# Ranking of neighbours and weight splits moved to the head, layer 1 and the last stage rewritten in a four-layer graph network

## The edit

`stage_head` now also loads and ranks every row tile of the adjacency, and splits the three later weights, storing the halves. `stage_finish` keeps support and x1 on chip, loads its weight already split, and loads the first two panels of the adjacency product. `stage_layer1` follows without a decision in between, is unrolled, turns two tiles back and multiplies three back, adds the bias to x1 on GpSimd, and gathers the first two groups at its end. One verdict and one branch stand in the place of three flags. In `stage_near` the three weighed neighbours are summed and turned by TensorE (FP32 products with the identity, added up in PSUM), the bias is a first row pair of the output product, and elu is two passes on VectorE behind two on ScalarE. The slow form, which these inputs do not take, is behind the other branch.

```diff
-def stage_head(nc, m, x_view):
+def stage_head(nc, m, a, x_view):
...
+                def load_weight(i):
+                    sp.dma_start(raw_w.rearrange("p (c n) -> p c n", c=DC), late_weights[i]).then_inc(w_loaded, 16)
+
+                def store_weight(i):
+                    sp.wait_ge(w_low, i + 1)
+                    sp.dma_start(m.w16[i], split_w[:, :, :].rearrange("p a n -> p (a n)")).then_inc(w_stored, 16)
...
+                load_weight(0)
...
+                    if t < T:
+                        wait(sp, ranked, t - 1)
+                        sp.dma_start(adj_row[:, b], m.adj_rows[t]).then_inc(row_loaded[b], 16)
+                    if t - 2 in split_at:
+                        store_weight(split_at[t - 2])
+                        if split_at[t - 2] < 2:
...
+                def rank(t):
+                    b, eight = t % 2, slice(8 * t, 8 * t + 8)
+                    dve.wait_ge(row_loaded[b], 16 * (t // 2 + 1))
+                    dve.tensor_copy(row_head[:, :], adj_row[:, b, 0:1])
+                    dve.max(m.near_value[:, eight], adj_row[:, b])
+                    dve.drain()
+                    dve.max_index(m.near_index[:, eight], m.near_value[:, eight], adj_row[:, b]).then_inc(ranked, 1)
+
+                def low_weight(i):
+                    dve.wait_ge(w_high, i + 1)
+                    dve.scalar_tensor_tensor(out=split_w[:, 1], in0=raw_w[:, :], scalar=SW, in1=split_w[:, 0],
+                                             op0=ALU.mult, op1=ALU.subtract).then_inc(w_low, 1)
...
                         lows(t - 1)
+                    if t:
+                        rank(t - 1)
+                    if t - 1 in split_at:
+                        low_weight(split_at[t - 1])
                 lows(T - 1)
+                rank(T - 1)
...
+                    if t in split_at:
+                        i = split_at[t]
+                        act.wait_ge(w_loaded, 16 * (i + 1))
+                        wait(act, w_stored, 16 * i)
+                        act.activation(split_w[:, 0], raw_w[:, :], ACT.Copy, scale=SW).then_inc(w_high, 1)
...
+        x1, sup = m.x1s, m.sup
...
-                sp.dma_start(raw_w[:, :, :], a["L1_gnn_weight"].rearrange("(c p) n -> p c n", p=P)).then_inc(w_loaded, 16)
+                sp.dma_start(w[:, :].rearrange("p a c n -> p (a c n)"), m.w16[0]).then_inc(w_loaded, 16)
...
-                for t in range(T + 2):
-                    if t < T:
-                        sp.wait_ge(x1_made, t + 1)
-                        sp.dma_start(m.x1[t], x1[:, t % 4]).then_inc(x1_stored[t % 4], 16)
-                    if t + 3 < T:
-                        load(t + 3)
-                    if t > 1:
-                        sp.wait_ge(s_low, t - 1)
-                        sp.dma_start(m.nat[SUP][t - 2], sup_split[:, t % 2]).then_inc(s_stored[t % 2], 16)
-                for i in range(4):
-                    sp.wait_ge(x1_stored[i], 16 * (T // 4))
+                load(3)
                 for b in range(2):
-                    sp.wait_ge(s_stored[b], 16 * G)
+                    sp.dma_start(m.late_panel[:, b], m.panels[b]).then_inc(m.late_loaded[b], 16)
+                for t in range(4, T):
...
+                    dve.scalar_tensor_tensor(out=sup[:, t, 1], in0=ps_s[:, t % 2], scalar=SS / (SX * SW),
+                                             in1=sup[:, t, 0], op0=ALU.mult, op1=ALU.subtract).then_inc(s_low, 1)
...
-def stage_check(nc, m):
+def stage_layer1(nc, m, a):
...
+                for t in range(T - 2):
+                    sp.wait_ge(ready, t + 1)
+                    sp.dma_start(panel[:, t % 2], m.panels[t + 2]).then_inc(m.late_loaded[t % 2], 16)
+                sp.dma_start(m.tail_w[:, :].rearrange("p a c n -> p (a c n)"), m.w16[2]).then_inc(m.tail_loaded, 16)
...
+                for t in range(T + 3):
+                    if t < T:
+                        b = t % 2
+                        pe.wait_ge(m.late_loaded[b], 16 * (t // 2 + 1))
+                        wait(pe, x2_made, t - 1)
+                        pairs = [((panel[:, b, 0, j], panel[:, b, 1, j]), (sup[:, j, 0], sup[:, j, 1])) for j in range(T)]
+                        product(pe, ps_o[:, b], pairs).then_inc(ready, 1)
+                    turn(t - 2)
+                    sequence(t - 3)
+                pe.wait_ge(reduced, 1)
+                for i in range(3):
+                    last = pe.transpose(ps_f[0:1, P * i:P * i + P], worst[:, i:i + 1], m.ident32[:, :])
...
+                for t in range(T):
+                    add_support(t)
+                    weigh(t - 4)
+                    parts_of(0, t, 1.0, pow1, norm1)
+                    score(t - 4)
+                    add_norm(t)
+                    parts_of(1, t, SX, pow2, norm2)
...
+                dve.scalar_tensor_tensor(out=worst[:, 2:3], in0=extent[:, 1:2], scalar=-1.0, in1=extent[:, 0:1],
+                                         op0=ALU.mult, op1=ALU.max).then_inc(reduced, 1)
                 dve.wait_ge(spread, 1)
-                dve.tensor_scalar(m.redo[:, 0:1], worst[:, 1:2], 0.0, None, ALU.is_gt).then_inc(done, 1)
...
+                for b in range(2):
+                    pool.wait_ge(row_stored[b], 16 * G)
+                for g in range(2):
+                    gather(pool, m, g)
...
+def gather(pool, m, g):
+    for b in range(2):
+        for k in range(NEAR):
+            i = 8 * (2 * g + b) + k
+            pool.indirect_dma_start(m.tail_near[:, g % 2, b, k], None, m.table.rearrange("t p n -> (t p) n"),
+                                    bass.IndirectOffsetOnAxis(m.near_index[:, i:i + 1], 0)).then_inc(m.tail_gathered[g % 2], 16)
...
+                        pool.wait_ge(h_copied, 2 * g + b + 1)
+                        pool.tensor_tensor(turned[:, g % 2, b, 1].rearrange("p c n -> p (c n)"), hidden[:, b],
+                                           turned[:, g % 2, b, 0].rearrange("p c n -> p (c n)"), ALU.subtract).then_inc(h_low, 1)
+                    if g + 2 < G:
+                        gather(pool, m, g + 2)
...
+                def turn(g):
+                    for b in range(2):
+                        pe.wait_ge(weighed, 2 * g + b + 1)
+                        wait(pe, h_copied, 2 * g + b - 1)
+                        for c in range(DC):
+                            for k in range(K):
+                                last = pe.matmul(ps_h[:, b, c * P:(c + 1) * P], near[:, g % 2, b, k, c * P:(c + 1) * P], m.ident32[:, :],
+                                                 start=k == 0, stop=k == K - 1)
+                        last.then_inc(h_ready, 1)
...
+                def output(g):
+                    par = g % 2
+                    wait(pe, rz_made, g - 1)
+                    for b in range(2):
+                        pe.wait_ge(h_low, 2 * g + b + 1)
+                        pe.matmul(ps_z[:, par, b], level[0:LOW + 1, :], bias[0:LOW + 1, :], start=True, stop=False)
+                        pairs = [((turned[:, par, b, 0, c], turned[:, par, b, 1, c]), (w[:, 0, c], w[:, 1, c])) for c in range(DC)]
+                        last = product(pe, ps_z[:, par, b], pairs, start=False)
+                    last.then_inc(z_ready, 1)
...
+                        act.copy(turned[:, g % 2, b, 0].rearrange("p c n -> p (c n)"), ps_h[:, b]).then_inc(h_high, 1)
+                        wait(act, h_low, 2 * g + b - 1)
+                        act.wait_ge(h_high, 2 * g + b + 1)
+                        act.copy(hidden[:, b], ps_h[:, b]).then_inc(h_copied, 1)
...
+                    act.activation(ez[:, par], ps_z[:, par], ACT.Exp, scale=1.0 / (SS * SW)).then_inc(ez_made, 1)
+                    act.activation(rz[:, par], ps_z[:, par], ACT.Relu, scale=1.0 / (SS * SW)).then_inc(rz_made, 1)
...
+                    for b in range(2):
+                        rows = near[:, g % 2, b, :, 0:D].rearrange("p k (h d) -> p k h d", d=DH3)
+                        for k in range(K):
+                            last = dve.tensor_tensor(rows[:, k], rows[:, k], weight[:, b, k].unsqueeze(2).broadcast_to([P, HEADS3, DH3]), ALU.mult)
+                        last.then_inc(weighed, 1)
...
+                    dve.scalar_tensor_tensor(out=rz[:, par], in0=ez[:, par], scalar=1.0, in1=rz[:, par], op0=ALU.min, op1=ALU.add)
+                    dve.drain()
+                    dve.wait_ge(loaded[par], 16 * (g // 2 + 1))
+                    wait(dve, stored[par], 16 * (g // 2))
+                    dve.scalar_tensor_tensor(out=res[:, par], in0=rz[:, par], scalar=-1.0, in1=x3[:, par],
+                                             op0=ALU.add, op1=ALU.add).then_inc(res_made, 1)
...
-                stage_finish(nc, m, a, x_view)
-                stage_check(nc, m)
-                m.stage_done()
-            with nc.If(nc.values_load(m.redo[0:1, 0:1].bitcast(I32)) > 0):
+                with ExitStack() as tail:
```

(265 more changed lines are left out.)

181 lines of the change are left out of this document (151 added, 30 removed).

## What the kernel has to compute

```python
def L0(X, S):                                  # two steps
    R = (S + eye) / rowsum(S + eye); Xf = Xa = X; Z = 0
    for s in range(2):
        A = softmax of logits (Xa@W1@W2@(Xa@W3).T), only the largest that hold 0.9 of a row kept
        Xf, Xa = R @ Xf, A @ Xa;  Z = Z + Xf @ U1[s] + Xa @ U2[s]
    return layernorm(X + Z) * gamma + beta
def L1(x, adj): return adj @ (x @ weight) + bias
def L2(...):    # attention over masked pairs; the diagonal alone counts where aggregator_matrix < 1
def L3(x, adj): # 16 heads; scores + (1 - adj) * -65500, softmax over neighbours, @ W_out + b_out, elu
h = relu(layernorm(x)); x = x + L0(h, adj)     # then the same with L1, L2, L3
```

## The kernel as it stood

| | |
|---|---|
| profiled execution | 1892.49 us, span 1890.6 us |
| busy: TensorE, VectorE, ScalarE, GpSimd | 1434.7, 1211.5, 627.1, 538.3 us |
| head, 26.8 to 200 us | TensorE busy 123.83 us, granted clock 0.96 |
| first and second stage, 200 to 1281 us | TensorE busy 955.1 us |
| finishing stage, 1281 to 1404 us | TensorE busy 55.89 us, clock 0.78 |
| traffic | 237.92 MB, 126 GB/s on average |

### One profiled run, no edit

The page is one execution under the profiler, slowest core; times in us unless marked ns, Lnnn a source line. Parts: engine busy times, 40 slices in busy tenths (PEclk is TensorE's granted clock), DMA queues, the critical chain, the costliest instruction groups (busy, mean ns, idle before and its releaser), DMA issues. The chain is left out here.

```text
span 1890.6 us, 22738 instructions
## 1 busy us (share of the span) xinstructions
PE 1434.7 (76%) x7272; PEld 692.7 (37%) x7272; DVE 1211.5 (64%) x3216; ACT 627.1 (33%) x889; POOL 538.3 (28%) x1255
## 2 busy tenths in 40 slices
PE   2777359999999969866999999992553998861454
PEld 1444124444444424323444444441221444430221
DVE  2222268888888424825889889804641777773896
ACT  2333224334433226335644544112430211120221
POOL 1111230233333003324445443004740111112551
PEclk9999679999999989988999999996895999995676
DMA  3332744444442070320111112204436655533452
GB/s 118 127 125 111 298 191 145 157 157 141 149 167 101 23 278 1 100 89 23 67 54 53 62 41 91 70 17 133 156 107 241 223 201 200 200 124 105 132 162 91
DMA packets 85800, 237.92 MB, mean 126 GB/s; under 512 B 10784, under 2 KB 10784, under 8 KB 73376
## 3 DMA queue, kind: packets, MB, share of 16 engines
q1 hardware_dynamic: 71552, 204.33, 30.7%
q10 hardware_dynamic: 10272, 19.01, 2.6%
q0 software_dynamic: 3840, 12.98, 2.3%
HBM read 160.66 MB, written 75.63 MB: 125 GB/s over the span
## 5 line engine op out<-in xcount | busy, mean ns | idle before, releaser
L170 PE MATMUL l_o<-l_sup,l_panel 128*128 128x512 f16 x256 | 98.0, 383 | 41.1 <-DMA l_x<-x 41.1
L1132 DVE TENSOR_REDUCE p_table<-p_logits 128x1 f32<-128x2048 f32 x32 | 73.1, 2286 | 82.6 <-PE p_logits L1869 69.2
L1151 DVE MAX8 p_cand<-p_below 128x8 f32<-128x64 f32 (+1 forms) x832 | 121.4, 226 | 3.1 <-issue 0.4
L985 POOL TENSOR_SCALAR p_table<-p_table 128x2 f32<-128x2 f32 x16 | 5.9, 370 | 337.2 <-ACT p_e L962 248.7
L170 PE MATMUL p_out_a<-p_xa,p_et 128*128 128x512 f16 x256 | 97.0, 379 | 1.6 <-ACT p_a L1572 1.6
L171 PE MATMUL l_o<-l_sup,l_panel 128*128 128x512 f16 x256 | 98.0, 383 | 0.0
L172 PE MATMUL l_o<-l_sup,l_panel 128*128 128x512 f16 x256 | 98.0, 383 | 0.0
L170 PE MATMUL p_out_r<-p_xb,p_panel 128*128 128x512 f16 x256 | 97.3, 380 | 0.0
L171 PE MATMUL p_out_r<-p_xb,p_panel 128*128 128x512 f16 x256 | 97.3, 380 | 0.0
L172 PE MATMUL p_out_r<-p_xb,p_panel 128*128 128x512 f16 x256 | 97.1, 379 | 0.0
L170 PE MATMUL p_out_r<-p_xv,p_panel 128*128 128x512 f16 x256 | 97.0, 379 | 0.0
(11 more groups left out here) (398 smaller groups left out, 3768.4 us busy)
## 6 DMA issues: line engine op xcount, KB each, us to landing
p_raw_panel<-in_adj_panels SPq DMA_DIRECT2D x16, 1024.0 KB, 7.6
p_adj_row<-in_adj SPq DMA_DIRECT2D x16, 1024.0 KB, 6.9
panels<-p_panel SPq DMA_DIRECT2D x16, 1024.0 KB, 4.9
p_panel<-panels SPq DMA_DIRECT2D x16, 1024.0 KB, 4.9
l_panel<-panels SPq DMA_DIRECT2D x16, 1024.0 KB, 6.6
l_adj_row<-in_adj SPq DMA_DIRECT2D x16, 1024.0 KB, 5.1
y<-p_u SPq DMA_DIRECT2D x32, 256.0 KB, 2.0
x<-l_x ACTq DMA_DIRECT2D x32, 256.0 KB, 4.7
```

The source lines that it names most:

```text
L170: pe.matmul(out, ah, bh, start=start and i == 0, stop=False)
L985: pool.tensor_scalar(v["goal"], v["total"], P_TOP, None, ALU.mult)
L1132: dve.tensor_reduce(self.val["row_max"][:, par, b:b + 1], self.ps_l[:, :], AX.X, ALU.max)
L1151: dve.max(self.cand[:, b, g], self.below[:, b, g * self.width:min(N, (g + 1) * self.width)])
```

## Timing with the edit

The kernel now needs 1.2% more time.

The changed kernel takes 1910.02 us (median of 4; 1908.12 to 1912.22) against 1888.7 us before: ratio 1.0118, 95% interval 1.0096 to 1.0139. The forecast was 1877 us.

A forecast was written before the change was run, and what follows sets the result against it. VectorE's order of work was taken to set the head's pace: head +88, reloading -38, layer 1 -28, flags and gathers -11, last stage -20, finishing stage -4, sum -13 us, giving 1877 us (1840 to 1912 eight times in ten).

The forecast's parts named there:

- the head's loop has no slack on VectorE at that place: Head: ranking between a tile's last splits and the next statistics, about 4.9 us, fourteen on the loop, some 69 us.
- the clock: Head: TensorE stands idle longer in each tile and gets a lower granted clock; 9 us added.
- the weight splits: Head: the three later weight splits add about 2.4 us each on VectorE.
- the stretch from finishing stage to layer 1: Between finishing stage and adjacency product: reloading and weight splitting go, about 38 us less; finishing stage itself 4 us less.
- layer 1: Adjacency product, 242 us: without the ranking on VectorE, TensorE alone sets the pace, about 28 us less.
- the stretch of flags and first gathers: The 56 us of ranking, flags and first gathers still hold last tile's chain and twelve gathers: about 11 us less.
- the last stage: Last stage, 142 us: TensorE takes about 40 us of VectorE's work, but the two-buffer loop allows only 20 us less.
- the way to the other side that was named: TensorE at lower clock in head and last stage: head costs 110 us, last stage gives nothing, 1918 us; slower overall 0.26.

## Afterwards

### Why the prediction was wrong

The main cause of the measured outcome is the place of the ranking. With everything else of the change kept and the ranking alone, with its row loads, put back into layer 1, the kernel took 1838.32 us, 2.5% less than before, where the change as made took 1910.02 us, 1.2% more. In the head the ranking cost 81.5 us; in the rewritten layer 1 it costs 3.3 us, and 2.8 us behind it.

- *Right: the head's loop has no slack on VectorE at that place.* Said were 4.9 us of ranking per tile between the last split and the next statistics, and a head 88 us longer; it became 97.4 us longer, with 4.71 us per tile. Put into VectorE's idle time between the splits of keys and values, the same ranking left the head 68.0 us shorter, so the place cost this, not the work or the traffic; 13.5 us stayed with the ranking in the head.
- *Sized too small: the clock.* 9 us were added for it. ScalarE waited 19.6 us more for the values product (36.0 to 55.6 us in 16 tiles): the granted clock in the head fell from 0.96 to 0.77 and the median of that product's first matmuls went from 379 to 634 ns, while TensorE idles 7.37 us ahead of a turn and not 2.69 us. With the ranking out of the head this wait was 41.6 us, so 14.0 of the 19.6 us are the ranking's; with fourteen rankings of 4.71 us on the loop, 65.9 us, that is 79.9 of the 81.5 us that it cost. The Trainium skill ("TensorE: Matmul & The Clock Gate", section "HAM oscillation — how this bites in real kernels") describes matmul bursts that each start at the low level after a wait; the trace agrees, with 1.03 us or slightly more for the turn in every one of the 16 tiles, where before 11 of them took 0.62 us.
- *Sized too small: the weight splits.* Their low halves were said to add 2.4 us each, 7 us in all; with the ranking out of the head, the three splits alone made it 15.9 us longer, 5.6 us of it a longer wait for the values product (36.0 to 41.6 us).
- *Right in sum: the stretch from finishing stage to layer 1.* Expected were 38 us less for the reloading and weight splitting ahead of the adjacency product and 4 us less for the finishing stage, measured 43.8 us less from first logits to first product of layer 1.
- *Wrong reason, too small: layer 1.* 28 us were expected because the ranking would leave VectorE; 38.8 us came, and 35.5 us of them stay with the ranking put back (241.7 to 206.2). So it was the rewriting that made layer 1 short. Before, turn and sequence product came one and two tiles later, and TensorE stood idle 23.2 us, 21.4 of them waiting for splits; now they come two and three tiles later, the loops are unrolled, and TensorE is busy 202.78 of 203.00 us. Which part of the rewriting did it was not taken apart. The forecast took the ranking's leaving for the cause, and so missed that it could have stayed. That the 10.8 us more than forecast here made up for the 9.4 us that the head was off is luck.
- *Right: the stretch of flags and first gathers.* From the last addition of layer 1 to the first scores of the last stage 11 us less were expected, 10.4 us less measured.
- *The step that failed: the last stage.* It was said that "the loop of gather, weighing and turn over two buffers allows less, so 20 us". VectorE was relieved as forecast (119.16 to 75.58 us busy, some 40 us expected), but the stage became 12.8 us longer, 32.8 us off, more than the whole error of the sum (17.2 against -13, 30.2 us). The two buffers did not let the loop run ahead: ScalarE made the exponential of the next group ahead of the copies of this group's sums, in the order in which the calls are written. The exponential waits for the next gather, and the gather after it for the copies, so a group took 17.04 us. With the two calls exchanged the stage took 139.6 us and not 155.2, the kernel 1897.38 us. The other 17 us of the forecast gain were not there either: in that run a loop over two groups, with 7.3 us of FP32 sums on TensorE in the turn that was read, sets the pace, and the groups come 14.4 us apart on average, hardly less than the 15.2 us before.
- *Half right: the way to the other side that was named.* It was TensorE at its lower clock in the head and in the last stage, 1918 us. The time came near it, but only the head's half happened, and 97.4 us and not 110; in the last stage the granted clock rose, from 0.69 to 0.84, and the turn of the chain that was read held no work of TensorE.

The gains and losses were read off as durations of instructions; what was not read in the new code is the order of calls on one engine across two groups.

### What to carry to other kernels

Before moving work to "an earlier stage that has the time", find in the trace of that stage which gap on that engine is not on the loop: 4.7 us a tile cost 81.5 us in the wrong place of the head, and in the rewritten layer 1, whose pace TensorE sets, 3.3 us, with 2.8 us behind it. When buffers are doubled, follow each engine's calls in their written order through two rounds: here one call that waits for the next round's data, put ahead of one that frees this round's buffer, held each gather back until the one before it had landed. A rewritten stage must be asked anew what it has room for: the reason to take work out of it may be gone.

### What the runs showed of the hardware that was not expected

A weight split in the head cost far more than its own time on one engine: three of them, 1.90 us on ScalarE and 2.29 us on VectorE each, made the head 15.9 us longer, since either half lies on the loop, in two tiles one after the other; in the second of them TensorE idled 4.9 us ahead of the turn and not 2.7 us, and the turn took 1.03 us and not 0.62, with each of the three weights. And summing three FP32 tiles by products with the identity is not cheap on TensorE: 24 such products, 48 records of 275 ns median, took 5.5 to 8.4 us a group.
